# Experts in 25 whole tiles and 11 tiles of two 64-row sides, in place of 39 whole tiles

## The edit

The tiles become 25 whole ones, as before, and 11 mixed ones behind them (numbers 25 to 35). A mixed tile holds two sides of 64 rows, each with an expert of its own; what an expert has left behind its whole tiles is put into sides. Where a whole tile was needed for what an expert has left, one or two sides are now.

- In a mixed tile the turned rows are the stationary operand, 64 columns for each side, and w1 is streamed, 512 elements a matmul: 16 matmuls, the two sides alternating in the column halves. Side 0 reads w1 and w2 where they lie; ScalarE copies those of side 1 (two copies of 1024 elements for w1, two for w2).
- The hidden rows come out unturned. VectorE adds b1 (loaded for each side by a broadcast DMA) from PSUM, permuting; TensorE turns the result with eight f32 transposes (`hturn`); ScalarE applies Gelu to both halves.
- `down` is 16 matmuls of 256 elements, alternating between the sides.
- VectorE adds b2 and multiplies by the gates one side at a time, and GpSimd adds the sides with two indirect DMAs, the second behind the first. The second one has 128 rows, of which 64 go to rows of the output that nobody reads.
- The table of the sides is worked out by VectorE in three slots among the whole tiles.

```diff
-N_TILES = (NT * P * TOPK - E) // P + E
+FULL = (NT * P * TOPK - E * (P - 1) + P - 1) // P
+SIDE = P // 2
+MIXED = ((NT * P * TOPK - FULL * P - E) // SIDE + E + 1) // 2
+N_TILES = FULL + MIXED
+MIX = 25
+MIX_END = MIX + MIXED
...
-        for name, ahead in (("rows", 4), ("meta", 3), ("w1t", 2), ("xturn", 2), ("up_a", 1), ("up_b", 1),
-                            ("down_a", 0), ("down_b", 0), ("moved_y", 0), ("add", 0)):
+        for name, ahead in (("rows", 4), ("meta", 3), ("bias", 2), ("w2t", 0), ("w1t", 2), ("xturn", 2), ("up_a", 1),
+                            ("up_b", 1), ("w1t_again", 2), ("down_a", 0), ("down_b", 0), ("hturn", 1), ("moved_y", 0), ("add", 0)):
...
+    def up_sides(j, half, expert):
+        at = slice(half * F // 2, (half + 1) * F // 2)
+        for k in range(KC):
+            pe.matmul(m.hT_bank[MIX % 2][0:SIDE, at], m.xT[j % 2][:, k, 0:SIDE],
+                      m.w1_sb[k][:, bass.ds(expert, 1), at].rearrange("p a n -> p (a n)"),
+                      start=(k == 0), stop=(k == KC - 1))
+            last = pe.matmul(m.hT_bank[MIX % 2][SIDE:P, at], m.xT[j % 2][:, k, SIDE:P], m.w1_side[:, k, at],
+                             start=(k == 0), stop=(k == KC - 1))
+        last.then_inc(m.s_up, 1)
+    def down_sides(j, half, expert):
+        y, hidden = m.bank_of(("down_a", TILE, j)), m.hidT[j % HIDDEN]
+        for c in range(half * FC // 2, (half + 1) * FC // 2):
+            pe.matmul(y[0:SIDE, 0:D], hidden[:, c, 0:SIDE],
+                      m.w2_sb[:, bass.ds(expert, 1), c, :].rearrange("p a n -> p (a n)"),
+                      start=(c == 0), stop=(c == FC - 1))
+            last = pe.matmul(y[SIDE:P, 0:D], hidden[:, c, SIDE:P], m.w2_side[:, c, :],
+                             start=(c == 0), stop=(c == FC - 1))
+        return last
...
+            elif name == "hturn":
+                pe.wait_ge(m.s_hid, 2 * (n - MIX + 1))
+                pe.wait_ge(m.s_gelu, 2 * n)
+                for c in range(FC):
+                    last = pe.transpose(m.hT_bank[1 - MIX % 2][:, c * P:(c + 1) * P],
+                                        m.hid[:, c * P:(c + 1) * P], m.ident[:, :])
+                    if c % (FC // 2) == FC // 2 - 1:
+                        last.then_inc(m.s_hturn, 1)
...
+            elif name == "w1t" and mixed(n):
+                act.wait_ge(m.s_up, 2 * (n - 1) if n == MIX else 2 * n)
+                for k in range(KC):
+                    last = act.copy(m.w1_side[:, k, :], m.w1_sb[k][:, bass.ds(e, 1), :].rearrange("p a f -> p (a f)"))
+            elif name == "w2t":
...
+                    act.wait_ge(m.s_down, n)
+                for half in range(2):
+                    at = slice(half * FC // 2, (half + 1) * FC // 2)
+                    last = act.copy(m.w2_side[:, at, :].rearrange("p c d -> p (c d)"),
+                                    m.w2_sb[:, bass.ds(e, 1), at, :].rearrange("p a c d -> p (a c d)"))
...
+                v.tensor_tensor(m.hid.rearrange("p (c q) -> p c q", c=FC)[:, :, half * P // 2:(half + 1) * P // 2],
+                                m.hT_bank[MIX % 2][:, at].rearrange("p (q c) -> p c q", c=FC),
+                                m.b1_rows[(n - MIX) % 2][:, at].rearrange("p (q c) -> p c q", c=FC),
+                                ALU.add).then_inc(m.s_hid, 1)
...
+                    for j in range(2):
+                        at = slice(j * SIDE, (j + 1) * SIDE)
+                        if j == 1:
+                            pool.wait_ge(m.s_add, m.added(n) + 16)
+                        to = bass.IndirectOffsetOnAxis(ap=m.to[0:at.stop, j, n - MIX:n - MIX + 1].bitcast(U32), axis=0)
+                        pool.indirect_dma_start(out=out, out_offset=to, in_=m.y_gated[n % 2][0:at.stop, :],
+                                                in_offset=None, compute_op=ALU.add).then_inc(m.s_add, 16)
```

More of the change, by code:

```diff
@@ L164, with mixed, whole, side @@
 AFTER = ((9, "o_move", 0), (17, "o_move", 1), (19, "ot", 0), (21, "ot", 1), (23, "cturn"), (26, "proj_a"), (27, "proj"))
+def mixed(n):
+    return MIX <= n < MIX_END
+def whole(n):
+    return n if n < MIX else n - MIXED
+def side(n, j):
+    return FULL + 2 * (n - MIX) + j
 def batch_of(n):
@@ L269, in schedule @@
     for j in range(STEADY, N_TILES):
-        for name, ahead in (("rows", 4), ("meta", 3), ("w1t", 2), ("xturn", 2), ("up_a", 1), ("up_b", 1),
-                            ("down_a", 0), ("down_b", 0), ("moved_y", 0), ("add", 0)):
-            if j + ahead < N_TILES:
+        for name, ahead in (("rows", 4), ("meta", 3), ("bias", 2), ("w2t", 0), ("w1t", 2), ("xturn", 2), ("up_a", 1),
+                            ("up_b", 1), ("w1t_again", 2), ("down_a", 0), ("down_b", 0), ("hturn", 1), ("moved_y", 0), ("add", 0)):
+            if j + ahead == MIX_END and name in ("w1t", "w1t_again"):
+                name = {"w1t": "w1t_again", "w1t_again": "w1t"}[name]
+            if j + ahead < N_TILES and name != "w1t_again" and (
+                    name not in ("bias", "w2t", "hturn") or mixed(j + ahead)):
                 slots[STEADY_AT + j - STEADY].pieces.append((name, TILE, j + ahead))
@@ L276, in schedule @@
     slots[STEADY_AT + 1].pieces.append(("padded", CROSS, B - 1))
+    for step in range(3):
+        slots[STEADY_AT + 4 + step].pieces.append(("sides", CROSS, B - 1, step))
     return [slots[at] for at in range(first, last)]
@@ L425, in for_experts @@
         heads = Arena(self.all_v)
-        self.w1t = [heads([P, KC, F]) for _ in range(2)]
+        w1t = [heads([P, KC, F]) for _ in range(2)]
+        self.w1_side = w1t[MIX % 2]
+        self.w2_side = w1t[1 - MIX % 2].rearrange("p k f -> p (k f)").rearrange("p (c d) -> p c d", c=FC)
+        late = Arena(self.loose)
+        third = late([P, KC, F])
+        self.b1_rows, self.hid = [third[:, k, :] for k in range(KC)], late([P, F])
+        self.w1t = {n: w1t[whole(n) % 2] if n < MIX or whole(n) % 2 == MIX % 2 else third
+                    for n in range(N_TILES) if not mixed(n)}
+        late = Arena(self.fc_sb.rearrange("p c n -> p (c n)"))
+        self.done, self.rem, self.sides = late([P, E]), late([P, E]), late([P, E])
+        self.rem_i, self.sides_i = late([P, E], I32), late([P, E], I32)
+        self.to = late([P, 2, MIXED], I32)
         last = Arena(self.p[:, P_RING // 2:, :].rearrange("p u n -> p (u n)"))
@@ L467, in signals @@
         self.s_squares = sem("tile_rows_turned")
-        self.s_w1_v, self.s_w1_a = sem("tile_w1_vector"), sem("tile_w1_scalar")
+        self.s_w1_v, self.s_w1_a, self.s_w2_a = (sem(f"tile_{x}") for x in ("w1_vector", "w1_scalar", "w2_side"))
+        self.s_b1_rows = [sem(f"side_b1_{i}") for i in range(2)]
+        self.s_hid, self.s_hturn = sem("side_hidden"), sem("side_hidden_turned")
+        self.s_to = sem("side_tokens")
     def filled(self, piece):
@@ L496, in rows_of, with rows_loaded, added, hidden @@
         return self.xs[:, at:at + T, 0:D]
+    def rows_loaded(self, n):
+        return self.s_tile_rows[n % X_RING], sum(16 + 16 * mixed(j) for j in range(n % X_RING, n + 1, X_RING))
+    def added(self, n):
+        return sum(16 + 16 * mixed(j) for j in range(n))
+    def hidden(self, n):
+        return self.hT_bank[whole(n) % 2]
     def tile_at(self, t):
@@ L629, in sync_attention @@
                     sp.wait_ge(m.s_routed, 2)
-                row = sp.value_load(m.tile_row[0:1, n:n + 1], min_val=0, max_val=E * REGION - P)
+                if n == MIX:
+                    sp.wait_ge(m.s_routed, 3)
+                if mixed(n - X_RING):
+                    sp.wait_ge(m.s_to, n - X_RING - MIX + 2)
                 if n >= X_RING:
@@ L636, in sync_attention @@
                     sp.wait_ge(*m.filled(("xturn", TILE, n - X_RING)))
-                sp.dma_start(m.x_rows[n % X_RING], ordered[bass.ds(row, P), :]).then_inc(m.s_tile_rows[n % X_RING], 16)
+                if mixed(n):
+                    for j in range(2):
+                        row = sp.value_load(m.tile_row[0:1, side(n, j):side(n, j) + 1], min_val=0,
+                                            max_val=E * REGION - P)
+                        sp.dma_start(m.x_rows[n % X_RING][j * SIDE:(j + 1) * SIDE, :],
+                                     ordered[bass.ds(row, SIDE), :]).then_inc(m.s_tile_rows[n % X_RING], 16)
+                else:
+                    row = sp.value_load(m.tile_row[0:1, whole(n):whole(n) + 1], min_val=0, max_val=E * REGION - P)
+                    sp.dma_start(m.x_rows[n % X_RING], ordered[bass.ds(row, P), :]).then_inc(
+                        m.s_tile_rows[n % X_RING], 16)
     for n in (BATCH_ENDS[0] - 1, B - 1):
@@ L774, in up @@
             for k in range(KC):
-                last = pe.matmul(m.hT_bank[j % 2][:, c * P:(c + 1) * P], m.w1t[j % 2][:, k, c * P:(c + 1) * P],
+                last = pe.matmul(m.hidden(j)[:, c * P:(c + 1) * P], m.w1t[j][:, k, c * P:(c + 1) * P],
                                  m.xT[j % 2][:, k, :], start=(k == 0), stop=(k == KC - 1))
```

(148 more changed lines are left out.)

90 lines of the change are left out of this document (68 added, 22 removed).

## The program it belongs to

```python
h = gelu(einsum('bsd,edh->bseh', x, w1) + b1)     # x: layer norm of the rows; w1: 8 x 256 x 1024
expert_out = einsum('bseh,ehd->bsed', h, w2) + b2  # w2: 8 x 1024 x 256
sel = take_along_axis(expert_out, top_i[..., None], axis=2)   # the two experts of a token
out = x + (top_p[..., None] * sel).sum(axis=2)
```

## Baseline

| | before |
|---|---|
| median of 3 runs | 698.26 us |
| profiled execution's own time | 697.79 us |
| its span in the profile | 696.0 us |
| TensorE busy (weight load) | 663.0 us, 95% (517.8 us, 74%) |
| VectorE busy | 481.7 us, 69% |
| ScalarE busy | 432.0 us, 62% |
| GpSimd busy | 263.6 us, 38% |
| mean granted TensorE clock | 0.992 of full speed |

### Profiler output for the unedited kernel

How to read it: one execution, slowest core, us unless ns; L and a number is a source line. 1 busy time by engine, 2 the same in 40 slices (tenths; PEclk the granted TensorE clock), 3 DMA queues, 4 the chain that set the end, 5 groups by cost and what they waited for, 6 DMA issues and landing times.

```text
span 696.0 us, 16351 instructions
## 1 busy us (share of the span) xinstructions
PE 663.0 (95%) x5099; PEld 517.8 (74%) x5099; DVE 481.7 (69%) x1319; ACT 432.0 (62%) x849; POOL 263.6 (38%) x589
## 2 busy tenths in 40 slices
PE   8887999999999999999989999999999999999996
PEld 4555576666766766676657588999999999999995
DVE  2497787686776887868874344448787878777781
ACT  4444657577576678877646578756566565656551
POOL 4233325454135445544266153723232323232322
PEclk9999999999999999999999999999999999999998
DMA  5545455544556455676396552422222222222221
GB/s 138 146 116 154 118 140 147 154 152 125 151 152 180 119 161 153 195 211 178 111 332 227 199 201 55 146 49 41 40 42 35 43 34 44 37 42 39 41 24 24
DMA packets 53150, 81.73 MB, mean 117 GB/s; under 512 B 9213, under 2 KB 42825, under 8 KB 52041
## 3 DMA queue, kind: packets, MB, share of 16 engines
q1 hardware_dynamic: 43593, 68.88, 34.5%
q0 software_dynamic: 7152, 9.57, 8.2%
q10 hardware_dynamic: 2320, 2.23, 0.9%
HBM read 54.80 MB, written 25.51 MB: 115 GB/s over the span
## 4 chain that ended last, share of the span: by engine, by line
PE 80%; DVE 7%; issue 4%; ACT 4%; POOL 4%; DMA 1%; ACTq 0%; DVEq 0%; POOLq 0%
PE attention_psum L775 20%; PE attention_psum L782 18%; PE attention_psum L767 8%; PE attention_psum L717 6%; PE attention_psum L736 6%; PE attention_psum L672 4%; PE attention_psum L661 4%; PE attention_psum L815 4%; PE attention_psum L666 4%; DVE neg_max L1262 2%; PE attention_psum L853 2%; ACT weights L958 2%; PE attention_psum L825 1%; POOL rstd L1442 1%; POOL tmp L1442 1%
## 5 line engine op out<-in xcount | busy, mean ns | idle before, releaser
L1262 DVE TENSOR_REDUCE neg_max<-attention_psum 128x2 f32<-128x512 f32 x256 | 165.4, 683 | 35.9 <-PE attention_psum L717 35.6
L944 ACT ACTIVATE weights<-attention_psum 128x512 f32<-128x512 f32 x256 | 147.4, 595 | 64.0 <-PE attention_psum L736 53.0
L1031 ACT ACTIVATE weights<-attention_psum,b_sb 128x128 f32<-128x128 f32 x312 | 89.2, 370 | 100.7 <-PE attention_psum L775 100.6
L775 PEld LDWEIGHTS attention_psum<-over,v 128*128 128x128 f32 x1248 | 145.2, 192 | 2.8 <-DVE over L1314 0.8
L775 PE MATMUL attention_psum<-over,v 128*128 128x128 f32 x1248 | 146.6, 275 | 0.1
L782 PE MATMUL attention_psum<-weights 128*128 x624 | 141.3, 379 | 0.3 <-issue 0.2
L1547 POOL DMA_INDIRECT out<-over x39 | 62.2, 1594 | 188.4 <-DVE over L1331 181.6
L782 PEld LDWEIGHTS attention_psum<-weights 128*128 128x128 f32 x624 | 115.7, 190 | 15.1 <-issue 0.7
L1314 DVE STREAM_TRANSPOSE over<-over 32x64 f32<-32x64 f32 x496 | 116.8, 235 | 6.4
L717 PE MATMUL attention_psum<-weights 99*128 99x256 bf16 x512 | 98.9, 275 | 7.2 <-DVE neg_max L1262 6.9
L736 PE MATMUL attention_psum<-weights 102*128 102x256 bf16 (+1 forms) x512 | 102.3, 274 | 1.9 <-ACT weights L944 1.2
(11 more groups left out here) (179 smaller groups left out, 761.1 us busy)
## 6 DMA issues: line engine op xcount, KB each, us to landing
parts<-weights SPq DMA_DIRECT2D x96, 128.0 KB
weights<-parts SPq DMA_DIRECT2D x64, 192.0 KB
weights<-parts SPq DMA_DIRECT2D x64, 128.0 KB
weights<-in_L_ffn_w SPq DMA_DIRECT2D x8, 1024.0 KB, 6.3
over<-ordered_rows SPq DMA_DIRECT2D x39, 136.0 KB, 2.1
weights<-parts SPq DMA_DIRECT2D x64, 64.0 KB
w_sb<-in_L_ffn_w SPq DMA_DIRECT2D x8, 512.0 KB, 3.9
weights<-in_L_ffn_w SPq DMA_DIRECT2D x8, 512.0 KB, 5.1
```

Source lines behind the costliest of these rows:

```text
L775: last = pe.matmul(m.hT_bank[j % 2][:, c * P:(c + 1) * P], m.w1t[j % 2][:, k, c * P:(c + 1) * P], m.xT[j % 2][:, k, :], start=(k == 0), st ...
L944: act.activation(m.p[:, u % P_RING, :], m.b_bank[u % B_RING], ACT.Exp, scale=SCALE[ORDER[u // H][0]]).then_inc(m.b_free[u % B_RING], 1)
L1031: last = act.activation(m.hidT[n % HIDDEN][:, c, :], m.hT_bank[n % 2][:, c * P:(c + 1) * P], ACT.Gelu, bias=m.b1_sb[:, bass.ds(gelu_expert ...
L1262: v.tensor_reduce(m.neg_max[:, :, h:h + 1], m.a_bank[u % A_RING].rearrange("p (t k) -> p t k", t=T), AXX, ALU.max, negate=True).then_inc(m ...
```

## Forecast, written ahead of the run

TensorE was taken to set the pace. Three fewer tiles, transposes, the last tile's wait and the tail summed as -21.1 + 24.2 + 3.0 + 4.4 = +10.5 us, so 708.5 us, 8 in 10 between 701 and 722.

## Measured

The edit cost 0.96% of the run time.

The change made the kernel slower: 704.08 us (median of 4 runs, 702.32 to 708.99) against 698.27 us before (696.93 to 698.81), a ratio of 1.0096 (95% interval 1.0073 to 1.0120), or 5.8 us. The profiled execution took 703.02 us, its span is 701.2 us, 5.2 us longer than before. The four executions differ by up to 6.7 us, the longer ones at a lower mean granted clock (708.99 and 705.14 us at 0.986 and 0.987, 703.02 and 702.32 us at 0.991 and 0.990), and a trace was kept of one.

The account below looks back on a forecast made before the run.

Parts of the forecast that it names:

- 24.2 us: Mixed tiles: the added TensorE time for eight f32 transposes in each of the eleven, at 2.2 us a tile.
- The sides overlap: Mixed tiles' matmuls: the two 64-column sides run together, so up and down stay near 7.0 us; otherwise 7 us more each.
- The transposes of the hidden rows at 2.2 us a tile: Mixed tiles: eight new f32 transposes on TensorE, put between 1.9 us at the matmuls' rate and 0.31 us each.
- TensorE sets the pace: Stage that changes: TensorE is busy throughout, one whole tile every 7.02 us, so three fewer tiles save 21.1 us.
- mixed tiles of 9.2 us: Steady state of the mixed tiles: TensorE needs 9.2 us for each and remains the limit.
- VectorE's extra work fits too: Mixed tiles in steady state: VectorE's added work was claimed to fit, with no size given.
- near the same limit: Mixed tiles in steady state: ScalarE's copies were put just under TensorE's 9.2 us a tile.
- Two adds of a tile, 9.0 us, just under TensorE's 9.2: GpSimd's adds in steady state: two serial adds 4.5 us apart take 9.0 us a tile, hidden under TensorE.
- forecast at 4.4: End of the program: each mixed tile adds its sides one after the other, so the tail grows by about 4.4 us.
- The last tile's wait for the copies of w2, 3 us: Last tile: uncovered turning, Gelu and two w2 copies at 1.04 us each delay the last down matmul by about 3 us.

## Looking back

### Why the prediction was right in its outcome, and where its steps failed

The forecast was 708.5 us, slower by 10.5; the kernel took 704.08 us, slower by 5.8 (profiled spans: 5.2). The direction held for the reason given first: what a mixed tile costs more eats most of what three fewer tiles save, and the end grows. Several terms were wrong, and in part they cancelled: 24.2 us were put on the mixed tiles, which cost 13.8 us more, while 3.7 us for a table and 1.3 us in the last tile were not in the sum. That the time came out as near as it did is in part luck.

**The main cause.** A mixed tile takes 8.27 us where a whole one takes 7.02, because VectorE has 8.2 us of work for it and TensorE an estimated 8.1; so the eleven give back 11 x 1.25 = 13.8 of the 3 x 7.02 = 21.1 us saved. The 7.3 us that are left go, and more: 3.7 us for the table that says which expert each side has, 4.3 us in the last tile's `down` (a wait of 2.9 us, and 1.4 us of slower matmuls), 4.0 us in the tail behind it (10.1 us in place of 6.1). That sums to 4.7 of the 5.2 us; the other 0.5 us was there before the table and the mixed tiles (the same `down` of a whole tile starts at 457.42 us, and at 456.82 us before). The sum follows TensorE; the adds had fallen behind by then and would have ended last even with a faster last `down`, as the last tile's first add waited 3.03 us for the add before it.

**The sides overlap: held.** With 64 columns each, the two sides' matmuls ran side by side, as was forecast: 3.4 us for `up` and 3.4 us for `down`.

**The transposes of the hidden rows at 2.2 us a tile: mis-sized.** Eight took 1.09 us. The attention's 128 records of transposes (19.6 us in all) were read as 64 transposes of 0.31 us; they are 128 of 0.15 us, as an f32 transpose leaves one record where an f32 matmul leaves two. The term was 24.2 us for the eleven tiles; eight transposes in each come to 12.0 us, and all that the tiles cost more was 13.8 us.

**"TensorE sets the pace" with mixed tiles of 9.2 us, "VectorE's extra work fits too": failed.** That TensorE was busy throughout the whole tiles before was read from rows that show adds alone; it was so (64.00 of 64 us). VectorE's work in a mixed tile had no number in the forecast. VectorE needs 8.2 us for a mixed tile: 4.0 for turning the rows, 2.1 for adding b1, 0.9 and 0.7 for b2 and the gates by side, 0.3 for the tokens, and short gaps. Removing six of eight transposes from TensorE gave nothing with one add a tile in place of two, side 1 being left out of the output (698.10 against 698.34 us); halving VectorE's turning on top brought the tiles from 8.18 to 7.41 us and the time to 689.74 us. In the kernel as changed TensorE, at an estimated 8.1 us, is just behind VectorE, so that neither should be worth much alone (for VectorE's turning alone that was not run). ScalarE, which the forecast put near the same limit, had room: 39.04 of 64 us busy. The add of b1 is dearer than its size suggests, 1.09 us for 512 elements, with both inputs read in steps of eight elements; another f32 add of 512 elements in the same trace, also from PSUM and SBUF, takes 0.69 us:

```profile
L1517 DVE TENSOR_TENSOR loose<-attention_psum,loose x22: 1059/1091/1114, 597.4 to 678.7; 128x512 f32<-128x512 f32 x22
...
L1646 DVE TENSOR_TENSOR loose<-attention_psum,weights x8: 680/691/692, 208.5 to 415.1; 128x512 f32<-128x512 f32 x8
```

(Durations are lowest, median and highest ns.) The Trainium skill, page "VectorE: DVE Perf Modes", section "The TRN2 errata — SBUF-src ops pay a fixed extra latency per instruction", gives (N+151)/0.96 ns for an f32 add, 691 ns for 512 elements: the trace agrees for the second row and not for the first, where the measurement decides. The order of reading is the difference that the code shows between the two; no run tested that it is the cause.

**The table of sides: left out of the sum.** VectorE works it out among the whole tiles, and nothing was put down for it. Its three slots took 24.75 us in place of 21.1, 3.7 us more. Spread over twelve slots, with one add a tile, it gave back 1.4 us (696.98 against 698.34 us), and with two adds a tile nothing that can be measured (704.55 us).

**Two adds of a tile, 9.0 us, just under TensorE's 9.2: failed by little.** The pair took 8.43 us a tile on average, more than the 8.27 us of the engines, so the adds fell behind and ended last from 635 us on. That is why the spread table did not make the kernel as changed faster; fewer transposes (706.17 us) ran into VectorE's 8.2 us as well. With one add the tiles still took 8.27 us, but the time was 698.34 us, 5.7 us less by the medians; the traces account for 4.7 us, of which 4.1 us are the tail (6.0 us in place of 10.1). Against the kernel before the tail grew by 4.0 us, forecast at 4.4. A 64-row add took 3.4 us to the next and a 128-row add 4.6, so half the rows are not half the time; by these two numbers an estimated 2.2 us of each does not go with the rows. The Trainium skill, page "DMA: Bandwidth & Descriptors", section "Anatomy of one DMA — SWDGE (gpsimd) path", tells of a fixed cost of about 2 us beside the bytes; the estimate of 2.2 us agrees with it.

**The last tile's wait for the copies of w2, 3 us: held,** with 2.93 us in which TensorE waited for ScalarE. Behind it TensorE ran at half speed for 2.7 us (granted clock 0.50), which the forecast did not have, and the last `down` took 5.0 us in place of 3.6.

### What to carry to other kernels

Where one engine is full and another stands at 79%, as VectorE did in the whole tiles (50.33 of 64 us), a rewrite that adds work to both is to be costed on each: after it, the larger sum sets the pace, and relieving the other alone shows nothing. A chain of DMAs that wait for each other is a third such sum. Work that is done once (here a table) stalls the slots it stands in where it is longer than their slack, and dealt out over more of them it can stall these too (1.4 of 3.7 us came back here). Serial adds at the end cost more by their number than by their rows (3.4 us for 64, 4.6 us for 128). Before a row is turned into a price, the instructions in the code are to be counted against its records.

### What the runs showed of the hardware

- After TensorE had waited 2.93 us, the granted clock fell from 2.4 to 1.2 GHz. The windows of the kernel after (columns as above) show the clock falling in the wait (0.91 from 683.0 to 686.0 us) and at 0.50 from 686.0 to 688.7 us, where the pairs of records are 0.43 us apart in place of 0.21. With one add a tile and the table spread, the same wait of 2.93 us left the clock at 1.00, as did one of 3.2 us in the run with half of VectorE's turning, so a wait of this length does not always bring it.

```profile
678.00:683.00 5.00, 5.00 (x44) 3.16 (x40) 1.98 (x4) 0.21 (x1) 2.74 (x2) 1.00 0.15 16
683.00:686.00 3.00, 0.13 (x2) 0.00 (x0) 0.82 (x3) 2.80 (x4) 0.25 (x1) 0.91 0.39 44
686.00:688.70 2.70, 2.64 (x14) 1.55 (x16) 0.00 (x0) 0.00 (x0) 1.42 (x1) 0.50 0.20 21
688.70:691.20 2.50, 2.40 (x22) 1.36 (x18) 0.00 (x0) 0.00 (x0) 1.56 (x1) 0.96 0.03 3
```

- An f32 transpose of 128x128 in a row of eight costs TensorE 0.12 us (eight take 1.09 us to the end of the last), half of an f32 matmul of 128 columns (0.235 us).
